# Attention scores on quarters of the array: four 64x64 products for one block-diagonal 128x128 product

### What is the reference?

```python
q = l2norm(q); k = l2norm(k)                 # 16 heads of 64 channels; 4 memory keys ahead of 1024 keys
dots = jnp.einsum('bhid,bhjd->bhij', q, k) * QK_SCALE
dots = jnp.einsum('hg,bgij->bhij', W_pre_th, dots)   # mixes the heads
dots = jnp.where(causal, mask_value, dots)
vk = jax.lax.top_k(dots, 64)[0][..., -1:]
dots = jnp.where(dots < vk, mask_value, dots)
attn = jax.nn.softmax(dots, axis=-1)
attn = jnp.einsum('hg,bgij->bhij', W_post_th, attn)
out = jnp.einsum('bhij,bhjd->bhid', attn, v)
```

### What was edited?

The queries stand undiagonalised in `qT`: head k of a pair on partitions 64k to 64k+63. The columns of a round (at most 1024) are cut in two halves. Four products of 64x64 follow one another: column half c goes to output partitions 64c, head k to bank k. One copy takes both banks, so a unit has one round and a single copy per pair up to 1024 columns (two rounds in the last unit), and the next round of products waits for that copy. The scores go out by two DMAs per round, queries come in by one DMA instead of two, and the zeroing of the block-diagonal tile is gone.

```diff
-        npiece = [len(pieces(wd)) for wd in width]
+        rounds = [1 if wd <= 2 * BANK else 2 for wd in width]
+        half = [wd // (2 * r) for wd, r in zip(width, rounds)]
...
         def write_scores(u, p):
...
-            sp.dma_start(s_dram[u % SCORE_SLOTS, p, :, 0:width[u]], stage[:, p % 2, 0:width[u]]).then_inc(
-                written[p % 2], 16)
+            for r in range(rounds[u]):
+                n = half[u]
+                at = slice(2 * n * r, 2 * n * (r + 1))
+                rows = s_dram[u % SCORE_SLOTS, p, :, at].rearrange("(k i) (c n) -> i c k n", k=2, c=2)
+                for c in range(2):
+                    sp.dma_start(rows[:, c], stage[64 * c:64 * c + 64, p % 2, at].rearrange(
+                        "i (k n) -> i k n", k=2)).then_inc(written[p % 2], 16)
...
         def stage_pair(u, p, part=EVERY):
...
-            for a0, n in pieces(width[u])[part]:
+            n = half[u]
+            for r in range(rounds[u])[part]:
                 act.wait_ge(qk_ready, staged[0] + 1)
...
-                a.activation(out, qk_ps[:, staged[0] % 2, 0:n],
+                a.activation(out, qk_ps[:, :, 0:n],
                              ACT.Copy).then_inc(qk_staged, 1)
...
         def scores(u, p, part=EVERY):
             if p % 4 == 0 and u >= 1:
-                pe.wait_ge(q_in[p // 4], 32 * u)
-            for a0, n in pieces(width[u])[part]:
-                if made[0] >= 2:
-                    pe.wait_ge(qk_staged, made[0] - 1)
-                te.matmul(qk_ps[:, made[0] % 2, 0:n], q_diag[:, p, :], kT[:, p, a0:a0 + n],
-                          start=True, stop=True).then_inc(qk_ready, 1)
+                pe.wait_ge(q_in[p // 4], 16 * u)
+            n = half[u]
+            for r in range(rounds[u])[part]:
+                if made[0] >= 1:
+                    pe.wait_ge(qk_staged, made[0])
+                for c in range(2):
+                    for k in range(2):
+                        a0 = n * (2 * r + c)
+                        ins = te.matmul(qk_ps[64 * c:64 * c + 64, k, 0:n], qT[64 * k:64 * k + 64, p, :],
+                                        kT[64 * k:64 * k + 64, p, a0:a0 + n], start=True, stop=True)
+                ins.then_inc(qk_ready, 1)
                 made[0] += 1
...
-                q_diag = sb(kv, "q_diag", [P, PAIRS, P])
+                qT = sb(kv, "qT", [P, PAIRS, 64])
```

More of the change, by code:

```diff
@@ L382, in _, with project @@
                         down(t)
-        def project(b, kT, v_sb, q_diag, w_o):
+        def project(b, kT, v_sb, qT, w_o):
             with ExitStack() as f:
@@ L427, in project @@
                 q_stored = [sem(f"p_q_stored{k}") for k in range(2)]
-                zeroed = sem("p_zeroed")
                 first_queries_in = sem("p_first_queries_in")
@@ L461, in _ @@
                         if c == 1:
-                            sp.wait_ge(zeroed, 1)
                             sp.wait_ge(q_stored[0], 32)
-                            for k in range(2):
-                                sp.dma_start(q_diag[64 * k:64 * k + 64, :, 64 * k:64 * k + 64],
-                                             q_dram[0, 64 * k:64 * k + 64]).then_inc(first_queries_in, 16)
+                            sp.dma_start(qT[:, :, :], q_dram[0]).then_inc(first_queries_in, 16)
                     for p in range(PAIRS):
@@ L470, in _ @@
                     sp.wait_ge(g_stored, 16 * PAIRS)
-                    sp.wait_ge(first_queries_in, 32)
+                    sp.wait_ge(first_queries_in, 16)
                     for k in range(2):
                         sp.wait_ge(q_stored[k], 16 * NT)
-                @block.gpsimd
-                def _(pool):
-                    nc.gpsimd.memset(q_diag[:, :, :], 0.0).then_inc(zeroed, 1)
                 @block.vector
@@ L606, in _, with attention @@
                     turn(len(normed) - 1)
-        def attention(b, kT, v_sb, q_diag, w_o):
+        def attention(b, kT, v_sb, qT, w_o):
             with ExitStack() as f:
@@ L621, in attention @@
                 stage = sb(f, "a_stage", [P, 2, J])
-                stage_first = stage[:, :, 0:PAIRS // 2 * (J // (PAIRS // 2))].rearrange(
-                    "p a (c w) -> p a c w", c=PAIRS // 2)
+                stage_first = stage[:, :, :].rearrange("p a j -> p (a j)")[:, 0:2 * PAIRS * P].rearrange(
+                    "p (h w) -> p h w", w=P)
                 regrouped = sb(f, "a_regrouped", [P, SLOTS, J])
@@ L716, in qk_count @@
                 def qk_count(u, p):
-                    return sum(npiece[:u]) * PAIRS + npiece[u] * (p + 1)
+                    return sum(rounds[:u]) * PAIRS + rounds[u] * (p + 1)
                 def mix_count(t):
@@ L782, in _, with load_queries @@
                     sp.dma_start(step_tab[:, :, :], step_table).then_inc(consts_in, 16)
[L783 to L789, removed]
+                    def load_queries(u, part):
+                        pairs = slice(4 * part, 4 * part + 4)
+                        sp.wait_ge(qk_ready, qk_count(u - 1, 4 * part + 3))
+                        sp.dma_start(qT[:, pairs, :], q_dram[u, :, pairs]).then_inc(q_in[part], 16)
                     def load_gates(u):
@@ L807, in read_group @@
                         if t == 0:
-                            sp.wait_ge(first_written, 16)
+                            sp.wait_ge(first_written, 32)
                         elif g == 0:
                             for k in range(2):
-                                sp.wait_ge(written[k], 64 * u)
+                                sp.wait_ge(written[k], 128 * (u + rounds[u] - 1))
                         if t >= SLOTS:
@@ L826, in _ @@
                     sp.wait_ge(qk_staged, qk_count(0, PAIRS - 1))
-                    sp.dma_start(s_dram[0, :, :, 0:width[0]].rearrange("a p w -> p a w"),
-                                 stage_first[:, :, :, 0:width[0]].rearrange("p a c w -> p (a c) w")).then_inc(first_written, 16)
+                    for c in range(2):
+                        rows = s_dram[0, :, :, 0:width[0]].rearrange("a (k i) (c n) -> i c (a k) n", k=2, c=2)
+                        sp.dma_start(rows[:, c], stage_first[64 * c:64 * c + 64, :, 0:half[0]]).then_inc(first_written, 16)
                     for t in range(SLOTS - 1):
@@ L1113, in stage_pair @@
                         if part.start is None and u == 1 and p < 2:
-                            act.wait_ge(first_written, 16)
+                            act.wait_ge(first_written, 32)
                         elif part.start is None and u >= 1:
-                            act.wait_ge(written[p % 2], 16 * (4 * (u - 1) + p // 2))
-                        for a0, n in pieces(width[u])[part]:
+                            act.wait_ge(written[p % 2], 32 * (4 * (u - 1) + rounds[u] * (p // 2)))
+                        n = half[u]
+                        for r in range(rounds[u])[part]:
                             act.wait_ge(qk_ready, staged[0] + 1)
-                            out = (stage[:, p % 2, a0:a0 + n] if u >= 1 else
-                                   stage_first[:, p // 4, p % 4, a0:a0 + n])
-                            a.activation(out, qk_ps[:, staged[0] % 2, 0:n],
+                            out = (stage[:, p % 2, 2 * n * r:2 * n * (r + 1)].rearrange("p (k n) -> p k n", k=2) if u >= 1 else
+                                   stage_first[:, 2 * p:2 * p + 2, 0:n])
+                            a.activation(out, qk_ps[:, :, 0:n],
                                          ACT.Copy).then_inc(qk_staged, 1)
@@ L1325, in macaron_kernel @@
                 v_sb = sb(kv, "v_sb", [P, KC, HD])
-                q_diag = sb(kv, "q_diag", [P, PAIRS, P])
+                qT = sb(kv, "qT", [P, PAIRS, 64])
                 w_o = sb(kv, "w_o", [P, PAIRS, D])
-                project(b, kT, v_sb, q_diag, w_o)
-                attention(b, kT, v_sb, q_diag, w_o)
+                project(b, kT, v_sb, qT, w_o)
+                attention(b, kT, v_sb, qT, w_o)
             ffn(b, 1)
```

### What did one profiled run look like?

How to read it: one execution, slowest core, us unless ns; L and a number is a source line. 1 busy time by engine, 2 the same in 40 slices (tenths; PEclk the granted TensorE clock), 3 DMA queues, 4 the chain that set the end, 5 groups by cost and what they waited for, 6 DMA issues and landing times. The chain is left out here.

```text
span 2120.6 us, 38963 instructions
## 1 busy us (share of the span) xinstructions
PE 1598.9 (75%) x11537; PEld 1059.4 (50%) x11537; DVE 1446.1 (68%) x4825; ACT 1209.9 (57%) x2945; POOL 901.6 (43%) x2355
## 2 busy tenths in 40 slices
PE   2397657788899999857433966577888999998765
PEld 1243535455566556536322435454555666565553
DVE  5646286667778778885755452866677787778747
ACT  1147226666778888745111562266677788787631
POOL 0000237766666655533000002377666666555510
PEclk9679557999999999978766885588999999999877
DMA  1104312333444445410011053123334454454100
GB/s 42 51 0 139 98 46 85 96 110 115 127 128 144 141 137 149 112 35 7 11 32 51 0 155 83 45 86 103 105 116 124 126 148 142 134 149 110 36 17 10
DMA packets 196481, 188.03 MB, mean 89 GB/s; under 512 B 124560, under 2 KB 157520, under 8 KB 196192
## 3 DMA queue, kind: packets, MB, share of 16 engines
q1 hardware_dynamic: 196192, 184.88, 30.0%
HBM read 94.62 MB, written 90.21 MB: 87 GB/s over the span
## 5 line engine op out<-in xcount | busy, mean ns | idle before, releaser
L1251 PE MATMUL a_at_ps<-a_post,a_probs 128*128 128x128 f32 x2560 | 420.6, 308 | 78.9 <-issue 67.5
L1167 ACT ACTIVATE a_attnT<-a_at_ps 128x512 f32<-128x512 f32 (+3 forms) x400 | 201.8, 505 | 406.4 <-PE a_at_ps L1251 405.3
L1251 PEld LDWEIGHTS a_at_ps<-a_post,a_probs 128*128 128x128 f32 x2560 | 353.5, 208 | 148.1 <-issue 129.1
L1209 PE MATMUL a_qk_ps<-kT,q_diag 128*128 128x260 f32 (+20 forms) x832 | 345.7, 512 | 50.7 <-POOL a_probs L851 39.0
L1224 PE MATMUL a_mix_ps<-a_regrouped,mix_pre 128*128 128x324 f32 (+54 forms) x776 | 338.3, 521 | 43.4 <-DVE a_mixed L951 29.9
L1010 DVE SCALAR_TENSOR_TENSOR a_probs<-a_shifted,a_kth,a_probs 128x140 f32<-128x140 f32 (+27 forms) x224 | 185.3, 827 | 184.0 <-DVE a_kth L989 152.4
L916 POOL TENSOR_SCALAR a_post<-mix_post,a_rtotal 128x128 f32<-128x128 f32 x256 | 199.6, 780 | 224.5 <-DVE a_rtotal L1016 219.9
L951 DVE TENSOR_SCALAR_CACHE_REDUCE a_mixed<-a_mix_ps 128x292 f32<-128x292 f32 (+50 forms) x388 | 190.1, 513 | 81.4 <-PE a_mix_ps L1227 73.4
L1121 ACT ACTIVATE a_stage<-a_qk_ps 128x260 f32<-128x260 f32 (+20 forms) x416 | 180.9, 439 | 88.3 <-PE a_qk_ps L1209 67.8
L989 DVE TENSOR_SCALAR a_keys<-a_shifted,a_side 128x140 uint32<-128x140 uint32 (+27 forms) x224 | 117.4, 524 | 136.0 <-POOL a_rank L891 135.8
L1224 PEld LDWEIGHTS a_mix_ps<-a_regrouped,mix_pre 128*128 128x128 f32 x776 | 141.9, 211 | 93.2 <-issue 43.5
(11 more groups left out here) (163 smaller groups left out, 2523.8 us busy)
## 6 DMA issues: line engine op xcount, KB each, us to landing
score_scratch<-a_stage SPq DMA_DIRECT2D x16, 514.0 KB, 4.0
q_scratch<-p_q_out SPq DMA_DIRECT2D x32, 256.0 KB, 3.5
gate_scratch<-p_gates SPq DMA_DIRECT2D x16, 512.0 KB, 4.2
a_gate_u<-gate_scratch SPq DMA_DIRECT2D x32, 256.0 KB, 3.7
score_scratch<-a_stage SPq DMA_DIRECT2D x16, 482.0 KB, 3.2
q_diag<-q_scratch SPq DMA_DIRECT2D x120, 64.0 KB, 2.5
score_scratch<-a_stage SPq DMA_DIRECT2D x16, 450.0 KB, 3.2
score_scratch<-a_stage SPq DMA_DIRECT2D x16, 418.0 KB, 2.7
```

Of the source, the lines that this page charges most:

```text
L1167: a.activation(kept, at_ps[:, turned[0] % 2, 0:n * P].rearrange("p (c r) -> p c r", c=n), ACT.Copy).then_inc(at_copied, 1)
L1209: te.matmul(qk_ps[:, made[0] % 2, 0:n], q_diag[:, p, :], kT[:, p, a0:a0 + n], start=True, stop=True).then_inc(qk_ready, 1)
L1251: ins = te.matmul(at_ps[:, turned[0] % 2, j * P:(j + 1) * P], probs[:, t % PROBS, a0:a0 + P], post[:, t % 2, :], start=True, stop=True)
```

### How fast was the old version?

| | before |
|---|---|
| median of 3 runs | 2123.15 us (2120.75 to 2124.38) |
| profiled execution, time | 2122.01 us |
| its span | 2120.6 us |
| mean granted TensorE clock | 0.859 |
| TensorE busy | 1598.9 us, 75% |
| VectorE busy | 1446.1 us, 68% |
| ScalarE busy | 1209.9 us, 57% |
| GpSimd busy | 901.6 us, 43% |
| DMA queue | 30.0% of 16 engines |

### Faster or slower?

Run time went up by 1.9%.

The changed kernel takes 2163.32 us (2160.36 to 2168.47, 4 runs) against 2123.77 us (2120.75 to 2126.55) for the kernel before: 1.0189 times the time, 95% interval 1.0165 to 1.0214, about 40 us slower.

The account below looks back on a forecast made before the run. The prediction took TensorE to bound the wide units (busy 95.34 of 100 us). Per item, 12 us of score time after absorption plus 3 us for the lost buffer, 2 x 15 = 30 us, gave 2150 us, range 2050 to 2180.

Parts of the forecast that it names:

- Eight passes take five stretches instead of four: Score products on TensorE: only neighbouring products overlap, adding a quarter of score time, about 26 us per batch item.
- the forecast of slower: Whole kernel: slower by over 0.2%, chance 0.53, at 2150 us.
- Matmuls start in program order: TensorE products: the skill's rule, taken to make likelier that a waiting second pass holds up all passes behind it.
- Of 26 us more work per item, 14 us are absorbed: Scores moved ahead of the rank check fill TensorE's 31.7 us idle there and feed ranks sooner, leaving plus 12 us per item.
- The first twelve rounds of scores lose their second buffer: Score rounds, first twelve: losing the second buffer costs an estimated 3 us more per item.
- One copy on ScalarE lies off the path: ScalarE's copying of scores: one copy instead of two lies off the path; no time was given for it.
- The other side: faster at 2053 us, with all quarters at once: Score products: a pair costs 2T, VectorE's 44.0 us rank wait mostly goes, 35 us per item; faster by over 0.2%, chance 0.38.

### Why the time came out as forecast, and the reason did not

The change lost about 40 us (2163.3 us against 2123.8 us; the two profiled executions, from which the parts below are read, lie 46.5 us apart). Two main causes of like size were found. The first is the score writes. Each is split in two, which puts off the first mix of the heads in each batch item: splitting the writes alone in the old kernel cost 17 us by the medians (2141.3 us), 14 us of it before the first group of eight queries was done, as the first read came 6.6 us after the issue of the write it waits for, not 3.8 us. In the changed kernel this start is 16.4 us longer in the two items. The second is TensorE's clock. In units 3 to 8 (of the 16 units of 64 queries, each with more keys than the one ahead of it) the cheaper scores left TensorE less to do, its granted clock fell from 0.94 and 0.95 to 0.86 and 0.83 in the two items, its other products took longer, and the stretch grew by 21.7 us in two items; when TensorE was given products to do that nobody reads, 11 to 15 us of that came back. About 8 us more were lost in units 9 to 12. There one long copy on ScalarE stood ahead of its other work, which in the old kernel, at an unchanged clock, cost 6 us; the clock was lower as well (0.96 for 0.99), and the two were not separated.

- **Eight passes take five stretches instead of four.** Wrong; this is the step on which the forecast of slower rested. A stretch is the time of one pass, and each float32 product makes two. The step assumed that a product's second pass holds up the products behind it, so that a pair of heads would cost a quarter more of TensorE's time. In the changed kernel four passes start within 0.02 us of each other and four more 0.45 us later, which we read as the first and the second passes of the four quarters; the eight end in 1.04 us, two stretches. TensorE did not spend a quarter more on the scores, it spent 144 us less (345.7 to 201.9 us busy). The trace before could have told: a burst of the values' products opens at 780.33 us with two passes that start 7 ns apart, where the assumption needs the first pass to stand alone until it is through. The prediction looked at the mean pace of the burst, which fits both.
- **Matmuls start in program order.** The Trainium skill (TensorE: Matmul & The Clock Gate, "What overlaps and what doesn't") says so. The trace does not name the product that a pass belongs to, so the starts recorded here, seven nanoseconds apart, neither bear this out nor speak against it; that a second pass blocks the other quarters was the prediction's own inference, and the runs refute it.
- **Of 26 us more work per item, 14 us are absorbed, as the scores fill TensorE's wait for the rank check and a shorter later half feeds the ranks sooner.** Wrong in sign. There was less work, and the wait for the check (a product that sums what the search has hit) grew from 36.3 to 46.5 us in units 3 to 8 of the first item. VectorE's wait for the rank stayed (31.6 us before, 32.0 us after, same units), so we take it that the ring through GpSimd and VectorE did not become shorter and TensorE came to the check earlier.
- **The first twelve rounds of scores lose their second buffer, 3 us per item.** A cost at the start was right, its cause and size were not: 7.3 and 9.1 us up to the first group. With whole rows written by one DMA, and the single buffer kept, the starts were back at 241.5 and 303.9 us (before 241.9 and 302.3). The prediction left the writes out of the sum, although the diff doubles their number and the queue issues them one by one.
- **One copy on ScalarE lies off the path.** Not so in the wide units: with the copy cut in two, and the second half put where the second piece had been, units 9 to 12 took 207.9 us for 213.7, at a clock of 0.99 for 0.96. There the relief of TensorE does reach the end, if only by 1.6 us against the kernel before; the whole kernel gained nothing (2165.9 us), as the narrow units lost as much. The Trainium skill (TensorEngine Tiling (Array Packing), "PSUM Bottleneck") warns that tiling speeds up TensorE but not the emptying of PSUM. The runs agree in part: the one copy takes 0.95 us, less than the 0.57 + 0.56 us of two, so it was not the total length of the copying that cost.
- **The other side: faster at 2053 us, with all quarters at once.** Its condition came true and its price did not: VectorE's wait for the rank was to go and stayed (44.0 us before, 45.3 after). A likely reason, not tested by itself, is that by the order of the program the rank hangs on a count that ScalarE makes after it has copied the turn (the turned probabilities), and the turn became longer (63.6 to 72.9 us in units 3 to 8 of the first item).

How far the clock is shown as the cause in units 3 to 8: split writes alone (253.2 us) and one copy alone (253.6 us) leave the first item's stretch near the old 252.1 us at clocks of 0.95; each kernel with cheap scores and no added products takes 261.5 us or more, at 0.83 to 0.86. A pass of the turn is no longer than before at the same level of the clock (294 for 291 ns at full, 440 for 433 ns at half), but 116 of 384 start at half clock where it was 41. With four added products a step that nobody reads the stretch takes about 256 us at 0.94 if they stand in all units. If they stand in units 1 to 6 alone it takes 258 us at 0.91, and most of what comes back does so in units 3 to 6, which have them (162.5 and 162.6 us for 167.6 and 167.0), and little in units 7 and 8, which do not (95.8 and 95.6 us for 94.2 and 98.3). This last kernel is faster by the work added to TensorE, 2152.8 us for 2163.3; filled everywhere it is slower, 2174.8 us, mainly since units 9 to 12 lose 6.9 us per item. A cost of changing the array from whole to quarters and back is no likely rival, as the added products do that once more in each step and these units still get faster. What the added products leave, 2.4 to 6.2 us per item, was not taken apart further; one copy and its order cost 1.5 and 1.3 us there in the old kernel. They change the clock and the order of TensorE's work at once, so the clock's share of the loss in these units is known only as 11 to 22 us.

So it was luck that 2150 us lay near the measured time (the prediction's own terms, 2123 and 30 us, add up to 2153): two errors cancelled, a cost of TensorE that did not exist, and costs of the queue and the clock that were not in the sum.

### What carries over to other kernels?

Ask of a cheaper product what its engine waits for next: in a ring of waits a TensorE that does less in each step may be granted a lower clock, as here, and its unchanged products pay. A layout that suits the array may have to be paid for by those who move the result; count the DMAs and the length of their runs at the point where everything waits for the first of them. To tell how products overlap, look at single starts in the trace; a mean pace fits more than one order.

### What did the runs show of the hardware?

Four float32 products of 64x64 on the four quarters run fully beside each other: eight passes of 482 columns in 1.04 us, as long as two passes of 484 columns on the whole array (1.08 us). A copy of both banks, 964 columns, took 0.95 us, against 0.57 + 0.56 us for two of 484 and 480. TensorE's clock switched between full and half in both kernels; in units 3 to 8 the time at half grew when its load fell and shrank when unread products were added (on the mean 0.94 to 0.95 before, 0.83 to 0.86 with the cheap scores, 0.91 to 0.94 with the added products). A pass of the turn took 291 to 294 ns at full clock and 433 to 440 ns at half. The Trainium skill (TensorE: Matmul & The Clock Gate, "What's actually happening") puts it that "the default state is throttled, and activity releases the throttle"; the windows of the filled kernels agree with it. Two writes with runs of 34 columns (2048 packets of 136 bytes) land so much later than one with runs of 68 (1024 packets of 272 bytes) that the first read started 6.6 instead of 3.8 us after the issue of the first write, for the same bytes; how much of it is the second issue and how much the shorter runs was not separated.
